# Aggregation of a two-layer graph network: destinations loaded once, copied per step by ScalarE, one transfer a step, rings of eight

### What is the reference?

```python
ex = jnp.exp(a - amax[dst])
den = jax.ops.segment_sum(ex, dst, num_segments=n)
alpha = ex / (den[dst] + 1e-16)
...
hs = (m2_s @ Ws_vlin).reshape(e, H, AS_)
hv = jnp.einsum('ecx,cd->edx', m2_v, Wv_vlin).reshape(e, H, AV, 3)
h = jnp.concatenate([hs, hv.reshape(e, H, AV * 3)], axis=-1)
agg = jax.ops.segment_sum(alpha * h, dst, num_segments=n)
```

### What does the change do?

All destinations are loaded by one transfer into `dsts` when the stage begins, laid out by edge group, and each step's four columns are copied by ScalarE from integers to floats in `dstf`, a ring of eight. SyncE issues only the value transfer in a step and waits for `weighted` alone. exval and wide become rings of eight, and ScalarE may run seven steps ahead. GpSimd takes its weights from exval's last columns, so that it reads the step table no more and waits for ScalarE ahead of both multiplications, and no longer for TensorE. VectorE waits for ScalarE in place of the transfer.

```diff
--- before.py
+++ after.py
@@ -921,56 +921,59 @@

         def sem(name):
             return ctx.enter_context(nc.semaphore(f"ag_{name}"))
-        idx = [sb(f"idx{u}", [P, 8], I32) for u in range(8)]
+        dsts = sb("dsts", [P, 4 * SUPER], I32)
+        dstf = [sb(f"dstf{u}", [P, 4]) for u in range(8)]
         val = [sb(f"val{u}", [P, 4, C]) for u in range(8)]
-        exval = [sb(f"exval{u}", [P, 4, W]) for u in range(4)]
-        wide = [sb(f"wide{u}", [P, 4, 3 * H]) for u in range(4)]
+        exval = [sb(f"exval{u}", [P, 4, W]) for u in range(8)]
+        wide = [sb(f"wide{u}", [P, 4, 3 * H]) for u in range(8)]
         hot = [sb(f"hot{u}", [P, 4, P]) for u in range(4)]
         loaded = [sem(f"loaded{u}") for u in range(8)]
-        nodes_in, zeroed, hot_done, weighted, ex_done, summed, added = (sem(x) for x in (
-            "nodes_in", "zeroed", "hot_done", "weighted", "ex_done", "summed", "added"))
+        nodes_in, dsts_in, zeroed, hot_done, weighted, ex_done, summed, added = (sem(x) for x in (
+            "nodes_in", "dsts_in", "zeroed", "hot_done", "weighted", "ex_done", "summed", "added"))

         iota = banks[4][:, 0:P]
         with nc.Block() as block:
             @block.sync
             def _(sp):
+                sp.dma_start(dsts[:, :], io["dsts"]).then_inc(dsts_in, 16)
                 sp.dma_start(g["nodes"][:, :, :], io["x"]).then_inc(nodes_in, 16)

                 def body(t):

-                    step_loads(sp, t, g["step_s"], ((weighted, t.n - 7), (hot_done, t.n - 7)),
-                               ((idx[t.slot8][:, :], io["eidx"], loaded[t.slot8]),
-                                (val[t.slot8][:, :, :].rearrange("p k c -> p (k c)"), g["h_dram"], loaded[t.slot8])))
+                    step_loads(sp, t, g["step_s"], ((weighted, t.n - 7),),
+                               ((val[t.slot8][:, :, :].rearrange("p k c -> p (k c)"), g["h_dram"], loaded[t.slot8]),))
                 loop(sp, body, 0, STEPS, STEPS)
                 sp.wait_ge(nodes_in, 16)

             @block.gpsimd
             def _(pool):
                 def body(t):
-                    s = pool.value_load(g["step_s"][0:1, bass.ds(t.n, 1)], min_val=0, max_val=SUPER - 1)
-                    ex = g["alpha"][:, bass.ds(4 * s, 4), :]
-                    pool.wait_ge(loaded[t.slot8], 32 * (t.eighth + 1))
-                    wait(pool, summed, t.n - 3)
-                    pool.tensor_tensor(exval[t.slot4][:, :, 0:CS].rearrange("p k (h c) -> p k h c", h=H),
+                    ex = exval[t.slot8][:, :, C:W]
+                    pool.wait_ge(loaded[t.slot8], 16 * (t.eighth + 1))
+                    pool.wait_ge(ex_done, t.n + 1)
+                    pool.tensor_tensor(exval[t.slot8][:, :, 0:CS].rearrange("p k (h c) -> p k h c", h=H),
                                        val[t.slot8][:, :, 0:CS].rearrange("p k (h c) -> p k h c", h=H),
                                        ex.unsqueeze(3).to_broadcast([P, 4, H, AS]), ALU.mult)
-                    pool.wait_ge(ex_done, t.n + 1)
-                    pool.tensor_tensor(exval[t.slot4][:, :, CS:C].rearrange("p k (x c) -> p k x c", c=AV),
+                    pool.tensor_tensor(exval[t.slot8][:, :, CS:C].rearrange("p k (x c) -> p k x c", c=AV),
                                        val[t.slot8][:, :, CS:C].rearrange("p k (x c) -> p k x c", c=AV),
-                                       wide[t.slot4][:, :, :].unsqueeze(3).to_broadcast([P, 4, 3 * H, AV]), ALU.mult)\
+                                       wide[t.slot8][:, :, :].unsqueeze(3).to_broadcast([P, 4, 3 * H, AV]), ALU.mult)\
                         .then_inc(weighted, 1)
                 loop(pool, body, 0, STEPS, STEPS)

             @block.scalar
             def _(act):
+                act.wait_ge(dsts_in, 16)
+
                 def body(t):
                     s = act.value_load(g["step_s"][0:1, bass.ds(t.n, 1)], min_val=0, max_val=SUPER - 1)
                     ex = g["alpha"][:, bass.ds(4 * s, 4), :]
-                    wait(act, weighted, t.n - 3)
-                    wait(act, summed, t.n - 3)
-                    act.activation(wide[t.slot4][:, :, :].rearrange("p k (x h) -> p k x h", h=H),
+                    wait(act, weighted, t.n - 7)
+                    wait(act, hot_done, t.n - 7)
+                    wait(act, summed, t.n - 7)
+                    act.activation(dstf[t.slot8][:, :], dsts[:, bass.ds(4 * s, 4)], ACT.Copy)
+                    act.activation(wide[t.slot8][:, :, :].rearrange("p k (x h) -> p k x h", h=H),
                                    ex.unsqueeze(2).to_broadcast([P, 4, 3, H]), ACT.Copy)
-                    act.activation(exval[t.slot4][:, :, C:W], ex, ACT.Copy).then_inc(ex_done, 1)
+                    act.activation(exval[t.slot8][:, :, C:W], ex, ACT.Copy).then_inc(ex_done, 1)
                 loop(act, body, 0, STEPS, STEPS)

             @block.vector
@@ -982,11 +985,11 @@
                 def body(m):
                     t = m
                     if t.inside(STEPS):
-                        dve.wait_ge(loaded[t.slot8], 32 * (t.eighth + 1))
+                        dve.wait_ge(ex_done, t.n + 1)
                         wait(dve, summed, t.n - 3)
                         dve.scalar_tensor_tensor(hot[t.slot4][:, :, :], iota.unsqueeze(1).to_broadcast([P, 4, P]),
                                                  g["block128"][:, bass.ds(t.n, 1)],
-                                                 idx[t.slot8][:, 4:8].unsqueeze(2).to_broadcast([P, 4, P]),
+                                                 dstf[t.slot8][:, :].unsqueeze(2).to_broadcast([P, 4, P]),
                                                  ALU.add, ALU.is_equal).then_inc(hot_done, 1)
                     t = m + -2
                     if t.inside(STEPS):
@@ -1005,7 +1008,7 @@
                     pe.wait_ge(ex_done, t.n + 1)
                     wait(pe, added, t.n - 3)
                     for k in range(4):
-                        ins = pe.matmul(banks[t.slot4][:, 0:W], hot[t.slot4][:, k, :], exval[t.slot4][:, k, :],
+                        ins = pe.matmul(banks[t.slot4][:, 0:W], hot[t.slot4][:, k, :], exval[t.slot8][:, k, :],
                                         start=(k == 0), stop=(k == 3))
                     ins.then_inc(summed, 1)
                 loop(pe, body, 0, STEPS, STEPS)
@@ -1367,7 +1370,7 @@
     query = np.pad(np.asarray(i["edge_attr_64"]), ((0, E - EDGES), (0, 0))).reshape(SUPER, 2, 256, 64)
     query = query.transpose(0, 1, 3, 2).reshape(SUPER, P, 256)
     return dict(
-        pack=lay_pack(i), x=x, eidx=eidx, ey6=ey6, sdst=sdst, dst3=dst3,
+        pack=lay_pack(i), x=x, eidx=eidx, dsts=dst.reshape(4 * SUPER, P).T, ey6=ey6, sdst=sdst, dst3=dst3,
         rin=np.concatenate([left, right], 2), yall=y.reshape(4 * SUPER, P, 4).transpose(1, 0, 2),
         query=query)
```

### Where does the old version spend its time?

How to read it: one execution, slowest core, us unless ns; L and a number is a source line. 1 busy time by engine, 2 the same in 40 slices (tenths; PEclk the granted TensorE clock), 3 DMA queues, 4 the chain that set the end, 5 groups by cost and what they waited for, 6 DMA issues and landing times. The chain is left out here.

```text
span 8652.9 us, 204396 instructions
## 1 busy us (share of the span) xinstructions
PE 7203.1 (83%) x48374; PEld 5958.3 (69%) x48374; DVE 7624.6 (88%) x18883; ACT 5158.5 (60%) x17363; POOL 5527.0 (64%) x5949
## 2 busy tenths in 40 slices
PE   4799999999999999999996677756888888888885
PEld 2688888888888888888885566633555555555555
DVE  3799999999999999999998555534999999999993
ACT  1466666666666666666664211112777777777771
POOL 0677777777777777777772677702777777777750
PEclk5799999999999999999998999955999999999995
DMA  1343333333333333333331566601333333333330
GB/s 71 92 109 106 105 105 106 105 105 106 106 105 106 105 105 106 105 105 105 106 105 57 170 181 181 181 3 47 92 88 89 89 89 89 88 89 89 88 72 19
DMA packets 854921, 859.39 MB, mean 99 GB/s; under 512 B 480448, under 2 KB 637760, under 8 KB 854208
## 3 DMA queue, kind: packets, MB, share of 16 engines
q0 software_dynamic: 241920, 413.20, 19.6%
q1 hardware_dynamic: 612928, 445.36, 18.0%
HBM read 709.51 MB, written 148.44 MB: 99 GB/s over the span
## 5 line engine op out<-in xcount | busy, mean ns | idle before, releaser
L1157 POOL DMA_INDIRECT ce_node<-tab_conv,ce_idx x1808 | 1708.7, 945 | 1059.8 <-issue 654.3
L484 POOL DMA_INDIRECT ae_gsrc<-tab_src,ae_idx x1616 | 1537.2, 951 | 890.6 <-issue 449.7
L487 POOL DMA_INDIRECT ae_gdst<-tab_dst,ae_idx x1616 | 1635.6, 1012 | 541.3 <-issue 539.4
L1247 PE MATMUL psum<-ce_prod,ce_plain 128*128 128x384 f32 x3616 | 1540.5, 508 | 337.8 <-DVE ce_prod L1220 275.1
L1232 ACT ACTIVATE ce_prod<-ce_raw,ce_y 128x64 f32<-128x64 f32 x5424 | 1465.1, 333 | 0.0
L1230 ACT ACTIVATE ce_prod<-ce_raw,ce_y 128x160 f32<-128x160 f32 x1808 | 753.4, 417 | 527.9 <-DVE ce_raw L1179 527.9
L729 ACT ACTIVATE ae_second_t<-psum 128x512 f32<-128x512 f32 x1212 | 731.5, 604 | 502.2 <-PE psum L639 496.2
L1249 PEld LDWEIGHTS psum<-ce_prod,ce_plain 128*128 128x128 f32 x3616 | 688.0, 190 | 479.9 <-issue 2.1
L1247 PEld LDWEIGHTS psum<-ce_prod,ce_plain 128*128 128x128 f32 x3616 | 547.2, 191 | 484.8 <-DVE ce_plain L1208 346.1
L647 PE MATMUL psum<-pack_sb,ae_first_t 128*128 128x200 f32 x3232 | 851.8, 345 | 2.2 <-ACT ae_first_t L725 2.0
L1008 PE MATMUL psum<-ag_exval,ag_hot 128*128 128x164 f32 x3616 | 615.3, 314 | 223.9 <-issue 116.2
(11 more groups left out here) (179 smaller groups left out, 19883.6 us busy)
## 6 DMA issues: line engine op xcount, KB each, us to landing
ag_val<-h_dram SPq DMA_DIRECT2D x452, 320.0 KB, 3.2
h_dram<-ae_hout SPq DMA_DIRECT2D x404, 320.0 KB, 2.2
ce_query<-in_query SPq DMA_DIRECT2D x452, 128.0 KB
ae_rin<-in_rin SPq DMA_DIRECT2D x404, 128.0 KB
ce_node<-tab_conv,ce_idx POOLq DMA_INDIRECT x1808
ae_gsrc<-tab_src,ae_idx POOLq DMA_INDIRECT x1616
ae_gdst<-tab_dst,ae_idx POOLq DMA_INDIRECT x1616
nodes<-in_x SPq DMA_DIRECT2D x2, 3920.0 KB, 14.0
```

What stands on the lines that cost most here:

```text
L484: pool.indirect_dma_start(gsrc[t.slot4][:, k, :], None, g["tab_src"], bass.IndirectOffsetOnAxis(ap=idx[t.slot4][:, k:k + 1], axis=0))\
L487: pool.indirect_dma_start(gdst[t.slot4][:, k, :], None, g["tab_dst"], bass.IndirectOffsetOnAxis(ap=idx[t.slot4][:, 4 + k:5 + k], axis=0))\
L1157: pool.indirect_dma_start(node[t.slot8][:, k, :], None, g["tab_conv"], bass.IndirectOffsetOnAxis(ap=idx[t.slot8][:, k:k + 1], axis=0))\
L1247: pe.matmul(b_a[t.slot], plain[t.slot4][:, k, :], prod[t.slot][:, k, 96:480], start=(k == 0), stop=False, skip_group_check=True)
```

### How fast was the old version?

| | before |
|---|---|
| time, median of 3 runs | 8659.92 us (8658.96 to 8663.35) |
| profiled execution, its own time | 8654.65 us |
| its span in the trace | 8652.9 us |
| busy share of the span: PE, DVE, ACT, POOL | 83%, 88%, 60%, 64% |
| aggregation stage: first value multiplication to the last | 4804.5 to 5623.9 us |
| one-hot tile (L987), mean | 751 ns |
| the two multiplications on POOL (L954, L958), mean | 620 ns, 847 ns |

### What was expected?

The prediction took SyncE's issuing to bound aggregation at 1.82 us a step, then GpSimd at 1.41: 452 x (1.82 - 1.41) = 185 us less, 5 us more at the beginning, 8660 - 185 + 5 = 8480 us, range 8462 to 8530.

### Did it help?

Faster: a run takes 2.2% less time than it did.

| | before | after |
|---|---|---|
| median | 8659.44 us | 8467.94 us (8466.17 to 8468.13) |
| ratio to before, 95% interval | | 0.9777 [0.9765, 0.9789] |
| profiled execution, its span | 8652.9 us | 8466.3 us |
| first to last value multiplication | 4804.5 to 5623.9, 819.4 us | 4810.1 to 5438.0, 627.9 us |
| the same over 451 steps | 1.817 us | 1.392 us |

191.5 us went, by the medians, and 819.4 - 627.9 = 191.5 us went between the first and the last multiplication of the stage.

The account below looks back on a forecast made before the run.

Parts of the forecast that it names:

- The value transfer comes late because SyncE issues it late: Aggregation stage: GpSimd idles for values, 173.9 us in 417 waits, because SyncE's two issues take 1.81 us a step.
- Without the index issue, 1.81 - 0.52 = 1.29 us a step or somewhat less stays for SyncE: SyncE's queue in aggregation: removing the index issue and one semaphore wait leaves 1.29 us a step or somewhat less.
- Then GpSimd sets the pace, at 1.41 us: Aggregation after the change: GpSimd bounds the step at 1.41 us, against 1.82 before, saving 185 us over 452 steps.
- 3 to 5 us more for loading all destinations at the beginning: Aggregation stage's beginning: loading all destinations ahead of the first values adds 3 to 5 us; 5 used in the sum.
- TensorE's busy time is 1.36 us a step, just under GpSimd's pace: Aggregation: TensorE's 74.08 us busy in 54.5 steps give 1.36 us a step, just under GpSimd's 1.41.
- ScalarE's third copy: ScalarE in aggregation: gets a third short copy, but is busy only 18.92 us of 100.
- The rival that the transfers themselves held the pace (8664 us): Aggregation: transfers, 0.65 busy, keep the step at 1.82 us and the early load is added; no separate chance given.
- The one that ScalarE or TensorE would hold the step at 1.5 us (about 8520 us): Aggregation: in-between case, ScalarE or TensorE holds the step at 1.5 us, about 8520 us; no separate chance given.

### Why was the prediction right, point by point?

The forecast was 8480 us (8462 to 8530); 8467.94 us was measured. The main cause of the gain, 191.5 us: SyncE's own work of issuing two transfers had set the pace of the aggregation at 1.82 us a step, and with the 4 KB index transfer taken off it GpSimd sets the pace, at 1.39 us. With the index transfer put back on SyncE, 167 of the 191.5 us came back.

- **The value transfer comes late because SyncE issues it late.** Right. With one index transfer a step put back on SyncE, and all else as changed, the kernel took 8634.6 us, 167 us more. With as many small packets brought by an eighth of the issues it took 8470.45 us: the cost lay in the issues, not in the packets. The sign in the profile before was that GpSimd waited for the transfer in 418 of 452 steps, although a transfer landed 3.2 us after its issue and the ring allowed seven steps, 12.7 us, of run-ahead: a queue that is ahead lets nobody wait.
- **Without the index issue, 1.81 - 0.52 = 1.29 us a step or somewhat less stays for SyncE.** Right in that this lies under GpSimd's pace; that the figure fits so closely is luck. With GpSimd's second multiplication cut to a third, SyncE set the pace, and its issues came every 1.297 us in the mean. But 1.81 us was the common step: one step in eight, where SyncE's loop of eight steps starts again, took 2.07 us, and the forecast left that out. Of the 1.297 us the common step is 1.22 us. It is shorter than 1.29 us by about the one semaphore wait that the change also takes from SyncE (with the index transfer put back, the step was 1.75 us against 1.81 before, 0.06 us), and the longer eighth step makes up for it.
- **Then GpSimd sets the pace, at 1.41 us.** Right, and a little too long: 1.392 us, the 1.39 us that the trace of before showed where loads lay waiting; no row gave the 0.02 us that the forecast put on top. The table read and the wait that GpSimd loses did not shorten that pace. With GpSimd's work cut the time fell to 8416.46 us, so it was what held the step. 0.425 us a step over 451 steps are 192 us, where 185 had been put down.
- **3 to 5 us more for loading all destinations at the beginning.** Too much: from the stage's first issue to its first multiplication it took 1.0 us more. These two terms, 7 us and 4 us, make up nearly all of the 12 us by which the time came out under the forecast.
- **TensorE's busy time is 1.36 us a step, just under GpSimd's pace.** Wrong if it is read as a bound, though it did not matter here: with less work on GpSimd the steps went through every 1.277 us over the whole stage. TensorE's busy time of a step, 1.36 us before and 97.00 / 72 = 1.35 us after, fell there to 97.08 / 79.4 = 1.22 us, so it was no lower bound of the step.
- **ScalarE's third copy and the rings.** The copy cost nothing that shows, as GpSimd ran without a gap. The rings of eight are not part of the gain: with exval and wide back in rings of four the kernel took 8469.15 us. The rival that the transfers themselves held the pace (8664 us) is out: they carry 236 GB/s now, and carried 181 before. The one that ScalarE or TensorE would hold the step at 1.5 us (about 8520 us) is out by GpSimd's 100 us of work in 100 us.
- **What moving the issue, not dropping it, would have given.** With the index transfer issued by ScalarE the kernel took 8533.22 us. ScalarE's step then was 1.51 us in the loop, and 1.91 us in one step of eight, over GpSimd's 1.39, and GpSimd's waits, 56 us behind the first, ended with the index transfer. Since the packets cost nothing where they came with few issues, the 65 us above the changed kernel are put down to ScalarE's issue work; no run took work off ScalarE to show it directly.

The Trainium skill's page "DMA: Bandwidth & Descriptors", in its section "Issuing engines are not separate DMA queues", says that starting transfers from several engines only saves the sequencer's time for starting them, "which is usually small relative to the DMA itself". The runs here agree with the first half: with the index packets issued by ScalarE in place of SyncE the value transfer landed no sooner (3.4 against 3.2 us), and yet the kernel took 101 us less. The second half misleads in this case: 0.52 us is small beside the 2.8 us in which an index transfer landed, but the value transfers, landing in 3.2 us and issued every 1.81 us, overlapped, while the two issues of a step followed each other, so it was 0.52 of a step of 1.82 us.

### What carries over to other kernels?

Where a consumer waits for a transfer whose ring would allow far more run-ahead than the time to landing, look at the spacing of the issues in the queue's timeline: if it equals the step, the issuing engine is likely the limit. Here the issue that was taken away moved only 4 KB, and the step went down to the next engine's back-to-back pace; read that pace from a stretch in which data lay ready. Before an issue is moved to another engine, take that engine's step from the loop, with its waits, as a mean over whole turns of the loop, and not from the beginning of the stage.

### What did the runs show of the hardware that was not expected?

- Issues on a queue, apart from what they move: 0.33 us for the issue instruction, 0.52 us from the index issue to the value issue, for a transfer of 4 KB. In the run that brought eight steps' indices by one transfer, of 32 KB in 1024 packets, its issue instruction took 0.39 us at one place in mid-stage.
- ScalarE with three copies and one issue took 1.28 to 1.32 us a step at the stage's beginning and 1.51 us in the loop, where three waits against counted values are added; SyncE with two issues took 1.60 us and 1.81 us in the same two places before the change. A step timed at a stage's beginning was some 0.2 us too short for the loop. What of it the waits cost and what the loop itself was not separated; one wait less was worth 0.06 us on SyncE.
- One step in eight, where the loop of eight steps starts again, was longer: 2.07 us against 1.81 on SyncE before the change, and 1.91 us against 1.51 on ScalarE with the index issue.
